# Feed-forward stage: the light layer's second product moved into the routing phase, normalised tokens kept

## What was changed

The light layer's second product is computed for all 64 tiles during the routing phase: per quad one product with twice the identity puts 2x into PSUM, four products add the light output, and ScalarE writes half of that back over x, four quads in each of the segments 2 to 5, between Exp and Ln. In the heavy phase L519 and GpSimd's copies of the hidden layer are gone. The normalised tokens of all tiles are kept in SBUF, and the second normalising is gone. The row of ones for the bias is written by GpSimd over the score row (1 x 8192), once the scores have been moved. Several loops are written out.

```diff
-        xr = sb("x_rms", [P, 2, QT, D])
+        xr = sb("x_rms", [P, NT, D])
+        ident2 = sb("ident_twice", [P, P])
-        hls = sb("light_hidden_group", [LH + 1, 2, GT * P])
...
         def _(pool):
-            pool.memset(hls[LH:LH + 1, :, :], 1.0).then_inc(ones_ready, 1)
-            pool.wait_ge(hl_ready, NQ + 2)
...
-                pool.tensor_copy(hls[0:LH, u, :], hl[0:LH, bass.ds(g * GT * P, GT * P)]).then_inc(hls_ready, 1)
+            pool.wait_ge(s_moved, 16)
+            pool.memset(hl[LH:LH + 1, :], 1.0).then_inc(ones_ready, 1)
...
-            with act.Fori(0, NSEG) as k:
+            def keep_light(n):
+                act.wait_ge(light_psum, n + 1)
+                act.activation(core.x[:, n * QT:(n + 1) * QT, :], bank[n % 4], ACT.Copy, scale=0.5
+                               ).then_inc(light_kept, 1)
+
+            EACH = (0, 4, 4, 4, 4)
+            for k in range(NSEG):
                 act.wait_ge(shift_ready, k + 1)
                 act.activation(e[:, :], shifted[:, :], ACT.Exp, scale=1.0 / EPS).then_inc(exp_ready, 1)
+                for n in range(sum(EACH[:k]), sum(EACH[:k + 1])):
+                    keep_light(n)
                 act.wait_ge(mass_ready, k + 1)
                 act.activation(logm[:, :], mass[:, 0:1], ACT.Ln).then_inc(log_ready, 1)
...
             picks(0, 0)
             picks(1, 1)
-            for half in range(2):
-                scale(half * QT, half)
+            dve.wait_ge(light_kept, NQ)
...
-                if scale_ahead:
-                    for half in range(2):
-                        dve.wait_ge(xg_psum, 2 * g + half + 1)
-                        scale((g + 1) * GT + half * QT, half)
...
+            pe.wait_ge(ones_ready, 1)
+            for n in range(NQ):
+                if n >= 4:
+                    pe.wait_ge(light_kept, n - 3)
+                pe.matmul(bank[n % 4], ident2[:, :], core.x[:, n * QT:(n + 1) * QT, :], start=True, stop=False,
+                          skip_group_check=True)
+                for t in range(QT):
+                    last = pe.matmul(bank[n % 4][:, t * P:(t + 1) * P], hl[:, (n * QT + t) * P:(n * QT + t + 1) * P],
+                                     w2l[:, :], start=False, stop=True, skip_group_check=True)
+                last.then_inc(light_psum, 1)
+            pe.wait_ge(light_kept, NQ)
...
-            with pe.Fori(0, NG // 2) as j:
-                for u in range(2):
-                    g = 2 * j + u
+            for g in range(NG):
+                for u in (g % 2,):
                     pe.wait_ge(pick_ready, g + 1)
                     for half in range(2):
-                        pe.wait_ge(xr_ready, 2 * g + NQ + half + 1)
                         for t in range(QT):
                             b, a = 2 * half + t // 2, t % 2
-                            last = pe.matmul(bank[0][:, b * P:(b + 1) * P], xr[:, half, t, :],
+                            last = pe.matmul(bank[0][:, b * P:(b + 1) * P], xr[:, g * GT + half * QT + t, :],
...
-                    pe.wait_ge(hls_ready, g + 1)
-                    pe.wait_ge(new_ready, g + 1)
-                    for t in range(GT):
-                        last = pe.matmul(bank[6 + t // 4][:, t % 4 * P:(t % 4 + 1) * P],
-                                         hls[:, u, t * P:(t + 1) * P], w2l[:, :], start=(t % 4 == 0), stop=False,
-                                         skip_group_check=True)
-                    last.then_inc(hls_used, 1)
...
+                    pe.wait_ge(new_ready, g + 1)
                     for t in range(GT):
                         last = pe.matmul(bank[6 + t // 4][:, t % 4 * P:(t % 4 + 1) * P], pickT[:, t, :],
-                                         y[:, t // 2, :], start=False, stop=True, skip_group_check=True)
+                                         y[:, t // 2, :], start=True, stop=True)
```

More of the change, by code:

```diff
@@ L220, in ffn_stage @@
         ones_ready = sem("ones_ready")
-        hls_ready = sem("hls_ready")
-        hls_used = sem("hls_used")
+        light_psum = sem("light_psum")
+        light_kept = sem("light_kept")
         pickT_psum = sem("pickT_psum")
@@ L270, in keep_new @@
                 pool.tensor_copy(core.stats[:, bass.ds(g * GT, GT), :], stats_new[:, :, :]).then_inc(stats_used, 1)
-            light_hidden(0, 0)
-            light_hidden(1, 1)
-            with pool.Fori(0, NG // 2 - 1) as j:
-                for u in range(2):
[L276 to L279, removed]
+            with pool.Fori(0, NG) as g:
+                keep_new(g)
         @block.scalar
@@ L298, in _ @@
             act.preload_act_table_set("natural_log_exp_and_others")
-            with act.Fori(0, NSEG) as k:
+            def keep_light(n):
[3 more added lines that the diff above has]
+            EACH = (0, 4, 4, 4, 4)
+            assert len(EACH) == NSEG and sum(EACH) == NQ
+            for k in range(NSEG):
                 act.wait_ge(shift_ready, k + 1)
                 act.activation(e[:, :], shifted[:, :], ACT.Exp, scale=1.0 / EPS).then_inc(exp_ready, 1)
+                for n in range(sum(EACH[:k]), sum(EACH[:k + 1])):
+                    keep_light(n)
                 act.wait_ge(mass_ready, k + 1)
@@ L334, in _, with scale @@
             dve.tensor_scalar(fac[:, :], tmp[:, :], 1.0 / ROOT_D, None, ALU.mult).then_inc(scales_ready, 1)
[L335 to L338, removed]
+            def scale(tile):
+                for t in range(tile, tile + QT):
+                    last = dve.tensor_scalar(xr[:, t, :], core.x[:, t, :], rs[:, t:t + 1], nm[:, t:t + 1],
                                              ALU.mult, ALU.add)
@@ L343, in _ @@
             dve.wait_ge(scales_ready, 1)
-            scale(0, 0)
-            scale(QT, 1)
+            scale(0)
+            scale(QT)
+            dve.tensor_scalar(ident2[:, :], core.ident[:, :], 2.0, None, ALU.mult)
             dve.wait_ge(w_loaded, 16 * W_LOADS)
@@ L353, in light @@
                 if ahead:
[L354 to L360, removed]
+                    scale((i + 2) * QT)
+            for i in range(NQ):
+                light(i, i % 2, i + 2 < NQ)
             dve.memset(neg_a[:, :], 0.0)
@@ L420, in _, with heavy @@
             picks(1, 1)
-            for half in range(2):
-                scale(half * QT, half)
-            def heavy(g, u, pick_ahead, scale_ahead):
+            dve.wait_ge(light_kept, NQ)
+            def heavy(g, u, pick_ahead):
                 if pick_ahead:
@@ L457, in _ @@
                 for u in range(2):
-                    heavy(2 * j + u, u, True, True)
-            heavy(NG - 2, 0, False, True)
-            heavy(NG - 1, 1, False, False)
+                    heavy(2 * j + u, u, True)
+            heavy(NG - 2, 0, False)
+            heavy(NG - 1, 1, False)
         @block.tensor
@@ L467, in light_T @@
                 for t in range(QT):
-                    last = pe.transpose(bank[u][:, t * P:(t + 1) * P], xr[:, u, t, :], core.ident[:, :])
+                    last = pe.transpose(bank[u][:, t * P:(t + 1) * P], xr[:, i * QT + t, :], core.ident[:, :])
                 last.then_inc(xrT_psum, 1)
@@ L481, in _ @@
             light_hidden(0, 0)
[L482 to L485, removed]
+            for i in range(NQ - 2):
+                light_T(i + 2, i % 2)
+                light_hidden(i + 1, 1 - i % 2)
             light_hidden(NQ - 1, 1)
```

## The program it belongs to

```python
def rms_norm(x, gamma):
    norm = jnp.linalg.norm(x, axis=-1, keepdims=True)
    return x / jnp.maximum(norm, 1e-12) * x.shape[-1] ** 0.5 * gamma
def ffn(x, gamma, w1, b1, w2, b2):
    h = rms_norm(x, gamma)
    h = jax.nn.gelu(h @ w1 + b1, approximate=False)
    return h @ w2 + b2                      # hidden width: 64 light, 512 heavy
def step(carry, _):                         # 50 times, over s = x . routing_token
    a_prev, b = carry
    a = constant - EPS * jax.nn.logsumexp((s + b) / EPS, axis=-1, keepdims=True)
    b = -jax.nn.relu(s + a)
    return ((a, b), None)
...
light_out = ffn(x, gamma_light, w1_light, b1_light, w2_light, b2_light)
sel_scores, sel_idx = coor_descent_route(x, routing_token, NUM_HEAVY)
```

## Baseline

| what | value |
|---|---|
| median of 3 runs | 3095.97 us (3093.31 to 3098.57) |
| profiled execution's own time | 3096.28 us |
| span of the profiled execution | 3094.5 us |
| ffn_a: VectorE reads the moved routing scores | at 77.19 us |
| ffn_a: TensorE busy from 84 to 132 us, granted clock | 0.00 us, 0.50 |
| ffn_a: TensorE busy from 216 to 242 us, granted clock | 22.25 us, 1.00 |
| ffn_a: VectorE's last write of the statistics | at 274.31 us |

### Its profile

The page is one execution under the profiler, slowest core; times in us unless marked ns, Lnnn a source line. Parts: engine busy times, 40 slices in busy tenths (PEclk is TensorE's granted clock), DMA queues, the critical chain, the costliest instruction groups (busy, mean ns, idle before and its releaser), DMA issues. The chain is left out here.

```text
span 3094.5 us, 55209 instructions
## 1 busy us (share of the span) xinstructions
PE 2137.9 (69%) x14046; PEld 1470.5 (48%) x14053; DVE 1969.8 (64%) x5649; ACT 1135.5 (37%) x2153; POOL 1523.5 (49%) x1687
## 2 busy tenths in 40 slices
PE   3184688888889528537999990088884389999800
PEld 1173244444444226436888870033333278878700
DVE  7764688888887576593334663378898923346632
ACT  3121477777777412213444440011111144444400
POOL 0010334334332001077777777566661777777674
PEclk9597799999999769758999995589996589999955
DMA  2900233333332000214555551100002155555513
GB/s 68 326 0 4 63 85 76 74 81 76 74 81 65 12 0 0 85 45 132 166 168 165 169 152 55 39 0 0 0 0 87 49 149 169 166 157 168 142 52 86
DMA packets 336803, 269.88 MB, mean 87 GB/s; under 512 B 42380, under 2 KB 310354, under 8 KB 336210
## 3 DMA queue, kind: packets, MB, share of 16 engines
q1 hardware_dynamic: 202578, 151.46, 17.4%
q0 software_dynamic: 32768, 67.17, 6.9%
q10 hardware_dynamic: 101376, 50.34, 6.7%
HBM read 141.22 MB, written 125.83 MB: 86 GB/s over the span
## 5 line engine op out<-in xcount | busy, mean ns | idle before, releaser
L1164 DVE TENSOR_REDUCE att_maxima<-all_psum 128x2 f32<-128x512 f32 x512 | 337.3, 680 | 73.7 <-PE all_psum L828 58.4
L957 ACT ACTIVATE att_exps<-all_psum 128x512 f32<-128x512 f32 x512 | 298.0, 591 | 113.9 <-PE all_psum L817 110.1
L1344 POOL DMA_INDIRECT slots_x<-moe_b_x_scaled,moe_b_pos x256 | 256.3, 1001 | 140.6 <-issue 77.7
L1344 POOL DMA_INDIRECT slots_x<-moe_a_x_scaled,moe_a_pos x256 | 255.6, 999 | 127.7 <-issue 77.7
L1355 POOL DMA_INDIRECT moe_b_gathered<-slots_y,moe_b_pos x256 | 247.5, 967 | 87.5 <-issue 79.0
L1355 POOL DMA_INDIRECT moe_a_gathered<-slots_y,moe_a_pos x256 | 247.6, 967 | 83.8 <-issue 80.6
L828 PE MATMUL all_psum<-att_k_stack,att_q_stack 128*128 128x256 bf16 x1024 | 201.1, 279 | 64.8 <-DVE att_maxima L1164 56.0
L1681 DVE TENSOR_SCALAR moe_b_lin<-all_psum 128x512 f32<-128x512 f32 x96 | 66.4, 692 | 247.4 <-ACT moe_b_act_glu L1519 247.0
L1681 DVE TENSOR_SCALAR moe_a_lin<-all_psum 128x512 f32<-128x512 f32 x96 | 66.4, 691 | 247.4 <-ACT moe_a_act_glu L1519 247.0
L817 PE MATMUL all_psum<-att_q_stack,att_k_stack 128*128 128x256 bf16 x1024 | 195.6, 274 | 3.4 <-DMA att_q_stack<-att_maxima_parts 2.6
L1429 PE MATMUL all_psum<-moe_a_w,moe_a_slot_x_T 128*128 x768 | 185.0, 384 | 0.0
(11 more groups left out here) (498 smaller groups left out, 5337.6 us busy)
## 6 DMA issues: line engine op xcount, KB each, us to landing
slots_x<-zeros SPq DMA_DIRECT2D x48, 512.0 KB, 6.9
moe_a_slot_x<-slots_x SPq DMA_DIRECT2D x96, 256.0 KB
slots_y<-moe_a_slot_y ACTq DMA_DIRECT2D x96, 256.0 KB
moe_b_slot_x<-slots_x SPq DMA_DIRECT2D x96, 256.0 KB
slots_y<-moe_b_slot_y ACTq DMA_DIRECT2D x96, 256.0 KB
att_k_stack<-att_parts SPq DMA_DIRECT2D x192, 96.0 KB
att_parts<-att_qk_parts SPq DMA_DIRECT2D x64, 192.0 KB, 2.1
att_q_stack<-att_parts SPq DMA_DIRECT2D x128, 64.0 KB
```

The costliest lines, as they stand in the source:

```text
L957: act.activation(probs[:, c % RING, :], bank[B_ATT[c % 2]], ACT.Exp, scale=float(1.0 / np.sqrt(DH))).then_inc(exp_ready, 1)
L1164: dve.tensor_reduce(maxima[:, qt, CH * pair:CH * (pair + 1)], bank[B_MAX[c % 2]].rearrange("p (h k) -> p h k", h=CH), AXX, ALU.max).then_i ...
L1344: pool.indirect_dma_start(out=slots_x, out_offset=bass.IndirectOffsetOnAxis(ap=pos[:, t, k:k + 1], axis=0), in_=xs_all[:, t, :], in_offset ...
```

## Timing with the edit

Change in run time: -0.72%.

The changed kernel takes 3074.19 us (median of 4 runs, 3071.93 to 3076.63) against 3097.13 us for the kernel before (median of 4 runs): 22.9 us less, a ratio of 0.9928 with a 95% interval of 0.9911 to 0.9945. The profiled execution of the kernel after has a span of 3071.0 us; the span before was 3094.5 us.

A forecast was written before the change was run, and what follows sets the result against it. TensorE and the steps it waits for were taken to bound the heavy phase. Each stage gains 13.6 + 4.5 - 6 = 12 us, two stages 24 us, giving 3072 us, range 3058 to 3086 us.

The forecast's parts named there:

- a gain of 18.1 us: Heavy phase, each stage: 13.6 us from eight groups without the light product, plus 4.5 us from the first gather's shorter wait.
- The main cause of the outcome: Heavy groups: without the light product the heavy product starts at about 226.3, not 228.0; 1.7 us a group, 13.6 us.
- The first gather: Start of heavy phase: its 9.1 us wait covers two groups' picks and one scaling; waiting for one group's picks saves 4.5 us.
- idle time: Heavy phase: beyond the first gather, the work VectorE and GpSimd are spared was idle time already, so it gains nothing.
- the price of the routing phase: Routing phase: row of ones about 7.2 us, TensorE starts about 84.4, late quads hold ScalarE's Ln and the descent: about 6 us.
- just too slow: Routing phase: four TensorE quads take 7.7 us against segments of 6.75 us, so TensorE falls behind.
- The strongest way to slower: Routing phase: TensorE stays at clock 0.50, quads take 3.84 us, last 33 us late; 3126 us. Chance of slower 0.07.
- the forecast 3 us: Routing phase: about 3 us more for TensorE's quads until the clock has risen from 0.50.

## Afterwards

### Why the prediction was right in its size and wrong in one step

The prediction was 3072 us, and 3074.19 us was measured. Its forecast of 24 us less was made of a gain of 18.1 us and a loss of 6 us in each of two stages; measured were 22.9 us in all. In ffn_a the trace has a gain of 18.9 us and a loss of 6.1 us.

**The main cause of the outcome was forecast as it is.** Taking the light layer's second product out of the heavy groups shortens each from 15.81 to 14.06 us, since TensorE's order of work is what a group lasts. The prediction said 1.7 us a group, 13.6 us a stage; the trace has 14.3 us. With this product left out and nothing else changed, the kernel before fell from 3100.96 to 3069.07 us, and the groups to 14.11 us. The ratio is 0.9904 with an interval of 0.9888 to 0.9921, and the 14.25 us a stage of the trace would be 0.9908.

**The first gather.** In the kernel before it waited 9.1 us for the picks of two groups and one scaling. Forecast was that half of this goes, 4.5 us; it lost 4.64 us. With the kept tokens alone the kernel before went from 3100.96 to 3092.0 us (ratio 0.9971), and its groups stayed at 15.81 us: what VectorE is spared inside the groups was idle time, as the prediction had it.

**The step that failed is the price of the routing phase.** The prediction had ScalarE's Ln stand behind the copies of late quads, "about 6 us". The size came out by luck, from another cause. In ffn_a of the kernel after no Ln waits for a quad: the last copy ends at 116.16 us and the last Ln begins at 118.85 us, and before the Ln of each of the segments 2 to 5 ScalarE sits idle for 2.6 to 2.7 us. What costs 5.33 us a stage is the row of ones. GpSimd's memset of 1 x 8192 elements takes 6.92 us and runs while VectorE shifts the scores, a TENSOR_SCALAR that took 0.34 us and now takes 5.67 us, to the memset's end. With the memset kept in length and in its place in time, but into a row that nobody reads, and TensorE let go 6 us earlier, the ratio was 0.9929, against 0.9928 for the kernel after; with no memset at all it was 0.9892, 11.8 us faster than that. The Trainium skill, "SBUF — State Buffer", section "Who interferes with whom", says that a tensor_scalar can enter a mode that uses the port pair shared with GpSimd, and that the engine that comes second is then blocked for the whole instruction; the 5.67 us row agrees. The same section says that an instruction with two SBUF inputs is held by a GpSimd instruction that reads SBUF, and not by one that only writes it; beside a memset, which only writes, the descent steps took 471 to 474 ns, and that agrees too.

**Two errors hid each other.** The first was the missing stall. The second was the size of the delay that was priced. The prediction took 1.92 us for a quad, from merged rows divided by their counts: 3.79 us for eight products and 1.95 us for sixteen. But the first stretch has waits for ScalarE in it, and each row also holds the end of its last product, past the start of the next row: that one starts 1.78 us and not 1.95 us behind the sixteen. The quads of the kernel after follow each other every 1.75 us (90.81, 92.56, 94.32), so four take 7.0 us. The segments last 7.05 us from Exp to Exp; the prediction's 6.75 us left out the step from the end of the last segment to the next Exp. So TensorE is not "just too slow" but just fast enough, and only its late start, behind the memset, is left of the delay. In the kernel after the fourth quad is ready at 94.52 us, and the Ln of the second segment could follow by about 95.0 us; without the stall that Ln would have been due at 92.35 us (91.60 us in the kernel before, and 0.75 us). By these rows the delay that the prediction priced at 6 us is worth about 2.7 us, an estimate.

The stall makes every segment 5.33 us late, and so covers this delay. When the memset was moved behind the first Exp, the stall went and the delay appeared: the second segment took 11.86 us in place of 7.05 us, 4.81 us more, with TensorE starting 1.76 us later than in the kernel after. The kernel took 3073.6 us (ratio 0.9916, interval 0.9900 to 0.9933), and the 0.9928 from before that move lies in this interval. The stall and the late start end in the same wait, so they do not add up.

**The sign was in the profile before.** Its stage begins with GpSimd's old row of ones and, beside it, a short VectorE row; in the heavy groups one of the picks stands beside GpSimd's copy of the hidden layer:

```profile
31.12 1.80 POOL L257 MEMSET ffn_a_light_hidden_group<- 1x2048 f32 x1 [30.66 <-POOLq L65]
31.18 1.80 DVE L324 TENSOR_SCALAR ffn_a_tmp<-x_stats 128x64 f32<-128x64 f32 x1 [1.29 <-PEq L65]
...
211.99 1.05 POOL L264 COPY ffn_a_light_hidden_group<-ffn_a_light_hidden 64x1024 f32 x1
212.07 1.06 DVE L413 TENSOR_SCALAR ffn_a_pick<-iota_row,ffn_a_slot_col 128x128 f32<-128x128 f32 x1
```

The first of the two TENSOR_SCALARs took 1.80 us and the pick 1.06 us, where the median pick took 0.28 us; in the groups VectorE had idle time, and this cost nothing. In the kernel after, where GpSimd does nothing at that time, the first one reads:

```profile
31.65 0.20 DVE L321 TENSOR_SCALAR ffn_a_tmp<-x_stats 128x64 f32<-128x64 f32 x1 [1.29 <-PEq L65]
```

The prediction read the length of that memset, multiplied it by four, and did not look at who stood still beside it.

**The strongest way to slower** was TensorE staying at a granted clock of 0.50 (1.2 GHz) through the routing phase. It did not happen. TensorE stood idle for 11.4 us until 84.88 us and was busy without a break from there; the granted clock was 0.50 up to 89.6 us and 1.00 (2.4 GHz) from 90.2 us on. The first two quads took 3.57 us and 2.36 us, against 1.75 us for the later ones, so that 2.4 us of the forecast 3 us were lost to the low clock.

**Open.** Small differences are left that no run isolates. The scores are read 0.75 us later in ffn_a, but 0.47 us of this stand already at the stage's first VectorE row (31.18 and 31.65 us), before anything of the change runs. Between the first and the last transposed copy of the light phase lie 24.1 us in ffn_b before and 25.0 us after; over both stages and all seven profiled kernels this distance varies from 24.1 to 25.1 us without following the change. The attention stage, whose code is the same, gave back 1.4 us of the lead (12.7 us at its start, 11.3 us at its end). It took 751.4 to 753.3 us in the profiles of the kernel after and its three variants, and 749.7 to 750.4 us in those of the kernel before and its two, one of which has TensorE's written-out loops. So chance alone is an unlikely reason, and those loops are not it; the reason itself was not looked for.

### What to carry to other kernels

Before putting a filler instruction on GpSimd, look at which VectorE rows run beside it: one of 0.34 us became 5.67 us under a memset on a single partition, while steps with two inputs in SBUF, beside the same memset, kept their 0.47 us. A row that is much longer than the same form elsewhere in the trace is the sign, and a GpSimd row that ends with it is the first suspect; a kernel without that row shows whether it is the cause. The held instruction counts as busy, so no idle time points at it. And price the work of an engine from the distance between two starts in a stretch in which it never waited; when two delays end in the same wait, removing one may show the other, so test them apart and together.

### What the runs showed of the hardware that was not expected

- GpSimd's memset of float32 ones over one partition took 1.80 us for 2048 elements and 6.92 us for 8192, 0.88 and 0.84 ns an element.
- VectorE's TENSOR_SCALAR from SBUF to SBUF lasted until that memset's end in the rows where they met: 5.67 us for 0.34 us (5.76 us where the memset wrote another row), 1.80 us for 0.20 us, 0.90 us for 0.34 us. Beside GpSimd's copy of 64 x 1024 elements a pick took 1.06 us for 0.28 us. A TENSOR_TENSOR with one input in PSUM (0.41 us) and the 0.47 us steps of SCALAR_TENSOR_TENSOR with the second input in SBUF ran beside it at their usual length.
- TensorE's granted clock rose from 0.50 to 1.00, with TensorE busy in all of each stretch, while DMA moved 344 GB/s at a share of 1.03 to 1.04. The 0.74 is a mean over both levels. The profile's windows of the kernel after (us; busy us and counts of PE, PEld, DVE, ACT, POOL; PEclk; DMA share; GB/s):

```profile
84.90:88.40 3.50, 3.50 (x10) 2.47 (x11) 2.84 (x12) 0.41 (x1) 0.00 (x0) 0.50 1.03 345
88.40:90.80 2.40, 2.40 (x12) 1.61 (x11) 2.04 (x10) 0.18 (x1) 0.00 (x0) 0.74 1.03 344
90.80:112.00 21.20, 21.20 (x123) 15.43 (x122) 16.53 (x72) 8.10 (x19) 0.00 (x0) 1.00 1.04 344
```
